# Cross attention: mask copied into the transposed-score banks by VectorE and ScalarE

**Trace summary.** The page is one execution under the profiler, slowest core; times in us unless marked ns, Lnnn a source line. Parts: engine busy times, 40 slices in busy tenths (PEclk is TensorE's granted clock), DMA queues, the critical chain, the costliest instruction groups (busy, mean ns, idle before and its releaser), DMA issues. The chain is left out here.

```text
span 2269.0 us, 38262 instructions
## 1 busy us (share of the span) xinstructions
PE 2081.7 (92%) x12243; PEld 1640.3 (72%) x12280; DVE 1428.1 (63%) x2937; ACT 1128.8 (50%) x1606; POOL 664.3 (29%) x654
## 2 busy tenths in 40 slices
PE   4898989689999996889999979999999999999997
PEld 2565655455555554778888868888998889988887
DVE  8666656256656662767556636666677676776774
ACT  4665666446566652232222225445655456554554
POOL 3564454423232313346778400000001000000001
PEclk8999999789999997999999989999999999999998
DMA  2352535300000003832745869989999899998963
GB/s 101 122 164 93 164 111 166 118 19 29 1 28 0 0 1 111 234 118 90 220 147 162 263 237 420 361 343 373 373 376 363 345 370 376 375 366 344 369 251 112
DMA packets 160117, 465.97 MB, mean 205 GB/s; under 512 B 23779, under 2 KB 94178, under 8 KB 130736
## 3 DMA queue, kind: packets, MB, share of 16 engines
q1 hardware_dynamic: 153040, 457.95, 54.1%
q0 software_dynamic: 7008, 7.18, 1.7%
HBM read 379.65 MB, written 87.56 MB: 206 GB/s over the span
## 5 line engine op out<-in xcount | busy, mean ns | idle before, releaser
L1851 PE MATMUL psum<-k_w,k_basis_h 128*128 128x256 f32 (+1 forms) x3040 | 638.4, 308 | 17.3 <-DVE k_basis_l L1928 16.9
L1851 PEld LDWEIGHTS psum<-k_w,k_basis_h 128*128 128x128 f32 x3040 | 494.6, 192 | 51.0 <-DVE k_basis_l L1928 20.1
L1851 PE MATMUL psum<-k_w,k_basis_l 128*128 128x256 f32 (+1 forms) x1520 | 464.5, 306 | 0.0
L1820 ACT ACTIVATE k_square<-k_a,marks 128x1024 f32<-128x1024 f32 x152 | 173.7, 1143 | 389.7 <-DVE k_a L1947 299.1
L1798 POOL DMA_INDIRECT out<-k_Y,k_token x38 | 67.0, 1762 | 912.3 <-DVE k_Y L1995 826.9
L1851 PEld LDWEIGHTS psum<-k_w,k_basis_l 128*128 128x128 f32 x1520 | 291.9, 192 | 12.3
L1928 DVE SCALAR_TENSOR_TENSOR k_basis_l<-k_square,k_basis_h 128x1024 fp32r<-128x1024 f32 x228 | 279.6, 1226 | 7.8
L813 DVE CUSTOM_DVE_ANT_0 psum<-psum,x_mask_bias 128x512 f32<-128x512 f32 x256 | 176.2, 703 | 127.2 <-PE psum L574 122.4
L1823 ACT ACTIVATE k_square<-k_square 128x1024 f32<-128x1024 f32 x228 | 241.9, 1061 | 7.2
L816 DVE TENSOR_REDUCE s_neg_max<-psum 128x1 f32<-128x512 f32 x256 | 167.9, 686 | 95.4 <-PE psum L574 95.3
L1557 ACT ACTIVATE m_hidden<-psum,m_b 128x512 f32<-128x512 f32 x128 | 88.0, 688 | 277.5 <-PE psum L1499 264.3
(11 more groups left out here) (306 smaller groups left out, 4010.2 us busy)
## 6 DMA issues: line engine op xcount, KB each, us to landing
k_w<-w_split SPq DMA_DIRECT2D x152, 1024.0 KB, 8.1
first_w<-w_split SPq DMA_DIRECT2D x38, 2048.0 KB, 7.9
k_w<-w_split SPq DMA_DIRECT2D x38, 2048.0 KB, 10.3
c_raw<-in_kan_sl_W SPq DMA_DIRECT2D x128, 256.0 KB, 3.8
w_split<-c_high SPq DMA_DIRECT2D x128, 256.0 KB, 2.5
w_split<-c_low SPq DMA_DIRECT2D x128, 256.0 KB, 3.0
listed<-d_blank SPq DMA_DIRECT2D x1, 8712.0 KB, 33.0
first_taken<-listed SPq DMA_DIRECT2D x19, 264.0 KB, 2.8
```

The costliest lines, as they stand in the source:

```text
L1820: ins = act.activation(s, a1[:], ACT.Tanh, bias=const["grid"][:, u:u + 1])
L1851: ins = pe.matmul(o, x[:, r, q, at], w[:, part, q, :], start=(first and q == 0 and i == 0 and opens), stop=(last and q == 3 and i == 2), s ...
```

**Starting point.**

- time, median of 3 runs: 2264.91 us (2263.91 to 2266.12)
- profiled execution: its own time / its span: 2270.82 us / 2269.0 us
- TensorE, VectorE, ScalarE busy over the span: 92%, 63%, 50%
- cross attention, 492 to 865 us: TensorE, VectorE, ScalarE busy: 360.0, 216.3, 232.3 us of 373
- of it, 596 to 696 us: TensorE, VectorE, ScalarE busy: 96.22, 58.67, 61.93 us; granted clock 1.00
- self attention, 164 to 264 us: the same: 92.32, 59.54, 61.09 us; granted clock 0.93
- cross: ScalarE's exponential waits for the mask matmul: 45.2 us, 50 times
- cross: VectorE's masked maximum waits for its scores: 100.6 us, 85 times

**Computes.**

```python
scores = jnp.einsum('bhqd,bhkd->bhqk', qh, kh) / jnp.sqrt(jnp.float32(D_K))
scores = jnp.where(mask == 0, jnp.float32(-1000000000.0), scores)
attn = jax.nn.softmax(scores, axis=-1)
out = jnp.einsum('bhqk,bhkd->bhqd', attn, vh)
```

**Change tried.** For the cross attention the second matmul goes. Instead the transposed mask (bf16) is copied into the score bank before the scores are made: by VectorE for the first tile of a unit, by ScalarE for the second, each one unit ahead. The score matmul then adds to what is in the bank (`start=False`). A copy waits until the last exponential has left its bank, and the score matmul waits for the copy. The order of the banks at the last two tiles of a batch is changed, for self attention too.

```diff
+    C_BANKS = [C_BANK + c % 3 for c in range(TILES - 2)] + [C_BANK, C_BANK + 2]
+    LAST_USE = [max(old for old in range(c - TILES, c) if C_BANKS[old % TILES] == C_BANKS[c]) for c in range(TILES)]
...
+        def fill(eng, copy, b, g, u, i, item):
+            c = 2 * (UNITS * g + u) + i
+            if item:
+                wait_read(eng, item)
+            if not (isinstance(b, int) and b == 0 and c < 3):
+                eng.wait_ge(probs_ready, b * TILES + LAST_USE[c] + 1)
+            copy(psum[:, C_BANKS[c], :], mask_biasT[:, u // 2, :]).then_inc(filled[i], 1)
...
                     c = 2 * (UNITS * g + u) + i
-                    if c >= 3:
-                        pe.wait_ge(probs_ready, b * TILES + c - 2)
-                    elif c == 0 and not (isinstance(b, int) and b == 0):
-                        pe.wait_ge(probs_ready, b * TILES)
-                    out_c = psum[:, C_BANK + c % 3, :]
-                    ins = pe.matmul(out_c, KT[:, 2 * pair + i, t * P:(t + 1) * P], QT[:, pair, :],
-                                    start=True, stop=not cross)
                     if cross:
-                        ins = pe.matmul(out_c, ident_b, mask_biasT[:, t, :], start=False, stop=True)
-                    ins.then_inc(scoresT_ready, 1)
+                        pe.wait_ge(filled[i], b * (TILES // 2) + UNITS * g + u + 1)
+                    elif c >= 3 or not (isinstance(b, int) and b == 0):
+                        pe.wait_ge(probs_ready, b * TILES + LAST_USE[c] + 1)
+                    out_c = psum[:, C_BANKS[c], :]
+                    pe.matmul(out_c, KT[:, 2 * pair + i, t * P:(t + 1) * P], QT[:, pair, :], start=not cross,
+                              stop=True, skip_group_check=cross).then_inc(scoresT_ready, 1)
...
                         exponentials(b, g, u)
+                        if cross and not (last and g == HG - 1 and u == UNITS - 1):
+                            new = following(b, g, u)
+                            fill(act, act.copy, *new, 1, mask_item(*new, begun, first))
...
                         if not (last and ahead):
-                            for _ in range(SCORES_IN[u]):
+                            for _ in range(min(1, SCORES_IN[u])):
+                                maximum(b + ahead, group, s)
+                                s += 1
+                        if cross and not (last and g == HG - 1 and u == UNITS - 1):
+                            new = following(b, g, u)
+                            fill(dve, dve.tensor_copy, *new, 0, mask_item(*new, begun, first))
+                        if not (last and ahead):
+                            for _ in range(max(SCORES_IN[u] - 1, 0)):
                                 maximum(b + ahead, group, s)
                                 s += 1
```

More of the change, by code:

```diff
@@ L204, in attention @@
             bias_v = sb("bias_v", [P, D])
+            filled = [sem("filled_by_vector"), sem("filled_by_scalar")]
             ctx_in, mask_in, mask_ready = sem("ctx_in"), sem("mask_in"), sem("mask_ready")
@@ L341, in sections, with following, mask_item @@
             return B - 1, n
+        def following(b, g, u):
+            return (b, g, u + 1) if u < UNITS - 1 else (b, g + 1, 0) if g < HG - 1 else (b + 1, 0, 0)
+        def mask_item(b, g, u, n, first):
+            if g or u % 2:
+                return None
+            t = u // 2
+            if first and u:
+                return 0, len(prologue) - 1 - TT + t
+            at = [i for i, item in enumerate(sum((early + late for early, late in items(0 if t == TT - 1 else HG - 1)), [])) if item[0] == "MT"]
+            if t == TT - 1:
+                return n[0], n[1] + at[0]
+            return n[0], n[1] + at[t] - (0 if u == 0 else count(items(HG - 1)))
+        def fill(eng, copy, b, g, u, i, item):
[5 more added lines that the diff above has]
+            copy(psum[:, C_BANKS[c], :], mask_biasT[:, u // 2, :]).then_inc(filled[i], 1)
         def next_item(at):
@@ L709, in exponentials @@
                         act.wait_ge(scoresT_ready, b * TILES + c + 1)
-                        act.activation(probsT[:, t % 2, 2 * (u % 2) + i, :], psum[:, C_BANK + c % 3, :],
+                        act.activation(probsT[:, t % 2, 2 * (u % 2) + i, :], psum[:, C_BANKS[c], :],
                                        ACT.Exp).then_inc(probs_ready, 1)
@@ L733, in prepare @@
                     act.wait_ge(w_low, 4)
+                    if cross:
+                        fill(act, act.copy, 0, 0, 0, 1, (0, len(prologue) - 1 - TT))
                 def step(b, g, n, first, last):
+                    begun = n
                     for u, (early, late) in enumerate(items(g, first, last)):
@@ L768, in read_item @@
                     elif kind == "MT":
+                        if not (isinstance(b, int) and b == 0):
+                            dve.wait_ge(filled[1], b * (TILES // 2) - (0 if i == TT - 1 else UNITS - 2 * i - 2))
                         ins = dve.tensor_copy(mask_biasT[:, i, :], src[:, 0:S // 2].bitcast(BF16))
@@ L835, in prepare @@
                         read_item(item, 0, (0, i))
+                    if cross:
+                        fill(dve, dve.tensor_copy, 0, 0, 0, 0, (0, len(prologue) - 1 - TT))
                 def step(b, g, n, first, last):
```

**Forecast.** The prediction took TensorE to bound the cross attention, busy 96 of 100 us. It estimated 354 us for that stage, 18 less than before, so 2265 - 18 = 2247 us, range 2229 to 2269.

**Outcome.** Slower: a run takes 0.81% more time than it did.

The change made the kernel slower: 2282.16 us (2280.75 to 2287.44, 4 runs) against 2264.74 us before, a ratio of 1.0081 with a 95% interval of 1.0063 to 1.0098. That is 17 us, and the stage of the change has all of it: the cross attention, from its first to its last weighted-value matmul, went from 372.0 us to 389.1 us, while the self attention kept its 346 us. The profiled execution after took 2280.75 us (span 2278.9 us).

The account below looks back on a forecast made before the run.

Parts of the forecast that it names:

- TensorE is the bound: Cross attention: TensorE busy 96 of 100 us at full clock; removing 256 mask matmuls takes about 61 us off it.
- The self attention as the measure: Self attention, without mask matmul and with fewer projections, takes 346 us against 372 in the cross attention: 26 us less.
- An estimate of 354 us for the stage: Cross attention after the change: more projections than self attention, copies, perhaps lost clock; 354 us, 18 less than before.
- three engines near 300 us each: Cross attention busy times: TensorE 299 us, ScalarE 307, VectorE 271 to 304, not overlapping perfectly.
- The durations of the copies: 128 copies per engine: 0.59 us each on ScalarE, 75 us in all; 0.43 to 0.69 on VectorE, 55 to 88.
- The way to the other side: Item reads delay ScalarE's copies; TensorE stalls 0.55 us on 128 units, 70 us against 61 saved: 2274 us; slower 0.17.
- Full clock may be lost where TensorE waits more: Cross attention: TensorE's full granted clock may be lost where it waits more; no separate size given.

**Why the prediction was wrong.**

The forecast was 2247 us, faster; measured were 2282.16 us, slower by 0.81%. The main cause of the outcome: taking the mask matmuls away brought 27 us, and the copies put in their place cost 46. With copies of the same time that nothing is tied to, 27 us were lost again; with copies of 16 columns that keep all their waits, 16. The first is the time that copies take in lists that work in order; the second is at most what it costs that a copy waits for an exponential and a score matmul for the copy.

- *TensorE is the bound, so the 61 us of mask matmuls come off the engine that sets the pace.* The count was right and the conclusion was not: with the mask matmuls gone and nothing put in, the kernel took 2235.83 us, 27 us below before. The rest went into waits that were there already: TensorE's time without work in the stage (the cross attention, from its first to its last weighted-value matmul) rose from 13.0 to 27.2 us (345.10 - 317.95), much of it ended by VectorE's maxima and ScalarE's exponentials. Nor is busy time all work: a matmul behind a wait shows 0.50 us (at 679.52 us after the change), where in a row they start 0.23 us apart.
- *The self attention as the measure: 346 us without mask matmuls, so 26 us to be had.* The number came out: the cross attention without mask matmul and without copies took 344.4 us. In part that may be luck: the self attention has fewer projections but a granted clock of 0.97 in place of 1.00, and no run separates the two.
- *An estimate of 354 us for the stage: the copies, the further projections and some lost clock together add 8 us to those 346.* This is the step that failed. Over the 344.4 us without copies the copies cost 45 us, and the stage took 389.1, against 372.0 before. The prediction had three engines near 300 us each and said that they would not overlap perfectly, but it took the overlap from a stage that has no copies: in the self attention VectorE and ScalarE are busy for 213 and 223 us of 346, and with the copies they are at 281 and 289 of 390. No engine is full there; what grew is TensorE's time without work, from 27.2 us without copies to 55.6. The engines meet at every unit, within two score banks and three transposed-score banks, and a unit waits for whichever list is late; which one that is changes within a batch, as the long waits show (ScalarE's item reads and exponential ahead of VectorE's copy; ScalarE's copy; VectorE's maxima). For the single units this is argued from the waits and not measured.
- *The durations of the copies.* 0.59 us on ScalarE was right (0.61). VectorE's 0.43 to 0.69 was a little low: 0.72 us into a bank. The Trainium skill, "VectorE: DVE Perf Modes", section "Why PSUM operands drop a tier", says that an operand in PSUM leaves an fp32 operation at the plain rate; the trace agrees, with 0.43 us from SBUF to SBUF against 0.72 into the bank for as many elements, though the first copies fp32 and the second bf16.
- *The way to the other side: item reads of ScalarE delay the copy of each second tile, TensorE stalls 0.55 us a unit, 70 us in all, for 2274 us.* The sign and the time of this rival came near. Its mechanism is in the trace, but not in each unit and not on ScalarE's copies alone: in each of three batches TensorE stood 2.2 us for a copy of VectorE that waited for an exponential behind two item reads, and 1.5 us for one of ScalarE. In the waits of its weight loads, the copies of ScalarE ended 23.0 us and those of VectorE 25.6. ScalarE's copies alone, with the other half of the mask matmuls kept, made the kernel 0.38% slower, VectorE's alone 0.68%. The prediction gave "slower" a chance of 0.17.
- *Not in the prediction:* VectorE's list, longer by its copies, stood still for 2.93 and 2.67 us at the two turns of its loop. With that loop written out both gaps were gone and the stage was 4 us shorter (385.1 against 389.1 us, one execution each); the whole kernel's gain from it, 2277.51 against 2282.16 us, is within the measurement's uncertainty.
- *Full clock may be lost where TensorE waits more.* It was: the stage's granted clock was 0.98, against 1.00 before and without copies. Taken in slices of 2 us, that is 6.8 us of full clock. So up to 7 of the stage's 17 us may be clock, an estimate for the case that TensorE set the pace in all of these slices; no run shows how much it was.

How the loss splits between single units, and whether copies at other places of the lists would cost less, was not tried.

**What to carry to other kernels.**

Work moved off the busiest engine is not free on engines that are 60% busy, if all of them work through the same small set of banks in order. The busy time of each engine over the stage did not tell what the copies would cost; the chain through one unit, in the order of the lists (item read, exponential, copy, score matmul), is where the long waits were found. Whether a sum along that chain would have given the time was not tried. The cheapest way to know what a removal is worth is a kernel with the work left out and nothing put in its place; here it showed 27 us to be had, and the copies then cost 46. A step that puts one more wait between two engines (empty bank, copy, matmul) costs even where its work is cut to 0.2 us: 16 us here, with two gaps of VectorE's loop among them.

**What the runs showed of the hardware.**

**A branch back can cost VectorE nearly 3 us once its list has grown.** Gaps of 2.65 to 3.00 us (2.93 and 2.67 after the change) appear only at the two turns of the loop, only in kernels that have VectorE's copies in its list, 16 or 512 columns long, bound to banks or not, and are gone where the loop is written out. The packets on one of the queues that the profile calls instruction rose from 35 before to 47 after; with ScalarE's copies alone they were 36, with the loop written out 40. The line of the queue table, before and after:

```profile
q14 instruction: 35, 0.29, 0.0%
```

```profile
q14 instruction: 47, 0.39, 0.1%
```

The Trainium skill, "Runtime: NRT & Kernel Launch", section "Instruction fetch mechanics", says that "a taken branch whose target isn't in the current 2-page window forces a DMA fetch of the target page before execution can continue"; the trace agrees, with the gaps and the packets above. That the list crossed such a size between the two kernels was not measured by itself.

**TensorE's granted clock fell behind long waits.** In the stage after the change it fell four times, behind waits of TensorE of 2.94 us (until 607.76 us), 2.18 (679.52), 2.67 (716.82) and 2.18 (788.67); behind the 2.17 us that ended at 571.73 it stayed at 1.00. Behind the first its matmuls came 0.42 us apart in place of 0.23 until about 612 us. Before, TensorE had no wait over 1.0 us in this stage, and the clock was 1.00 throughout. Five stretches of 4 us in the kernel after the change (length, then busy us of TensorE, its weight loads, VectorE, ScalarE and GpSimd, then granted clock, DMA share and GB/s):

```profile
608.00:612.00 4.00, 3.26 (x11) 1.96 (x14) 3.51 (x10) 0.89 (x2) 0.00 (x0) 0.57 0.00 0
612.00:616.00 4.00, 3.89 (x24) 2.38 (x23) 2.87 (x9) 3.74 (x8) 0.87 (x1) 1.00 0.00 0
680.00:684.00 4.00, 4.00 (x18) 1.71 (x17) 0.70 (x1) 2.58 (x4) 0.00 (x0) 0.57 0.00 0
717.00:721.00 4.00, 3.26 (x11) 1.92 (x15) 3.52 (x10) 0.83 (x2) 0.00 (x0) 0.60 0.00 0
789.00:793.00 4.00, 4.00 (x17) 1.71 (x17) 0.70 (x1) 2.58 (x4) 0.00 (x0) 0.57 0.00 0
```

The granted 0.57 is mostly the lower level of 1.2 GHz, and 1.00 is 2.4 GHz. Two of the four waits are those behind VectorE's gaps. With the loop written out the clock fell all the same, five times, so the gaps are not what it takes.

**A copy of 16 columns into a bank takes 0.2 us**, 0.205 on VectorE and 0.192 on ScalarE, against 0.72 and 0.61 for 512 columns: a third of the time, or near it, for a 32nd of the columns.
